# Issue order of the last three pipeline steps in a fused eight-image vision tower

**Trace summary.** How to read it: one execution, slowest core, us unless ns; L and a number is a source line. 1 busy time by engine, 2 the same in 40 slices (tenths; PEclk the granted TensorE clock), 3 DMA queues, 4 the chain that set the end, 5 groups by cost and what they waited for, 6 DMA issues and landing times. The chain is left out here.

```text
span 522.9 us, 10421 instructions
## 1 busy us (share of the span) xinstructions
PE 453.3 (87%) x4041; PEld 299.6 (57%) x4041; DVE 392.1 (75%) x729; ACT 246.7 (47%) x329; POOL 67.9 (13%) x119
## 2 busy tenths in 40 slices
PE   5887898789899899989989999998997787878775
PEld 1353366557577567757656775765675554433354
DVE  1355895947996998799699879969967356289977
ACT  1120364174457347445734744563373422258593
POOL 6000101010111102011110201111010010013300
PEclk9997789899999999999999999999999998999999
DMA  3779325156415605541670552144050050000004
GB/s 112 183 155 310 101 71 137 60 124 154 116 50 147 164 33 123 139 127 36 145 178 30 122 135 71 30 94 124 1 124 3 1 121 3 0 2 0 0 21 140
DMA packets 45091, 48.26 MB, mean 92 GB/s; under 512 B 5634, under 2 KB 38148, under 8 KB 45060
## 3 DMA queue, kind: packets, MB, share of 16 engines
q1 hardware_dynamic: 45006, 47.78, 35.5%
q10 hardware_dynamic: 54, 0.05, 0.0%
HBM read 18.03 MB, written 4.21 MB: 43 GB/s over the span
## 5 line engine op out<-in xcount | busy, mean ns | idle before, releaser
L700 DVE TENSOR_REDUCE negm<-score 128x4 f32<-128x1024 f32 x64 | 75.7, 1218 | 17.1 <-PE score L1128 16.0
L913 ACT ACTIVATE pt<-score 128x1024 f32<-128x1024 f32 x64 | 62.1, 1025 | 14.4 <-PE score L1159 13.6
L1083 PE MATMUL bank<-xt,wqkv 128*128 128x256 f32 x256 | 62.4, 393 | 1.6 <-ACT xt L884 1.6
L1083 PEld LDWEIGHTS bank<-xt,wqkv 128*128 128x128 f32 x256 | 47.8, 194 | 14.6 <-issue 7.7
L1128 PE MATMUL score<-ks,qs 96*128 96x256 bf16 x256 | 38.7, 285 | 15.1 <-DMA ks<-parts 7.7
L530 POOL TENSOR_TENSOR hb<-h,bproj 128x512 f32<-128x512 f32 x16 | 20.4, 1273 | 210.5 <-DVE h L744 134.3
L896 ACT ACTIVATE qkf<-bank,bqk 128x256 f32<-128x256 f32 x64 | 26.7, 467 | 30.1 <-PE bank L1083 30.1
L1159 PE MATMUL score<-qs,ks 99*128 99x256 bf16 x256 | 36.4, 280 | 5.0 <-DMA qs<-mt 2.8
L1128 PEld LDWEIGHTS score<-ks,qs 96*128 96x128 bf16 x256 | 22.1, 100 | 30.3 <-DMA ks<-parts 11.2
L918 ACT ACTIVATE kp<-kp,small 128x1024 f32<-128x1024 f32 x16 | 18.4, 1149 | 44.2 <-DVE kp L715 44.2
L1142 PE MATMUL heads_out<-pt,va 128*32 128x256 f32 x512 | 35.6, 397 | 0.0
(11 more groups left out here) (171 smaller groups left out, 854.2 us busy)
## 6 DMA issues: line engine op xcount, KB each, us to landing
qks<-parts SPq DMA_DIRECT2D x48, 256.0 KB, 4.3
xin<-in_x SPq DMA_DIRECT2D x8, 768.0 KB, 5.1
columns<-padded_gray SPq DMA_DIRECT2D x24, 256.0 KB
qs<-parts SPq DMA_DIRECT2D x48, 128.0 KB, 2.5
ks<-parts SPq DMA_DIRECT2D x48, 128.0 KB, 2.5
padded_gray<-gpad SPq DMA_DIRECT2D x8, 258.0 KB, 2.6
out_h<-hall SPq DMA_DIRECT2D x8, 256.0 KB, 2.1
wqkv<-in_L_attn_w_qkv SPq DMA_DIRECT2D x1, 768.0 KB, 6.8
```

The costliest lines, as they stand in the source:

```text
L700: v.tensor_reduce(negm[0][:, t, n:n + 4], score[g % 2][:, :, :].rearrange("p a (b s) -> p (a b) s", b=2), AX.X, ALU.max, negate=True).then ...
L913: a.activation(pt[:, g % 4].rearrange("p h t s -> p h (t s)"), score[g % 2][:, :, :], ACT.Exp).then_inc(exp_done, 1)
L1083: last = mm(dst[:, c * S:(c + 1) * S], wqkv[L][:, kc, col:col + P], xt[:, kc, :], start=(kc == 0), stop=(kc == KC - 1))
```

**Old kernel.**

- median of 3 runs: 526.53 us (525.45 to 529.12)
- profiled execution: 524.72 us, span 522.9 us
- TensorE (PE) busy: 453.3 us, 87%
- VectorE (DVE) busy: 392.1 us, 75%
- ScalarE (ACT) busy: 246.7 us, 47%
- GpSimd (POOL) busy: 67.9 us, 13%
- mean granted TensorE clock: 0.977

**Task.**

```python
h = edges(x)                                                # 8 x 256 tokens x 256
h = h + softmax_attention(layernorm(h), w_qkv0, w_proj0)    # 16 heads of 16; row maximum of the scores subtracted
h = h + layernorm(h) @ ternary(weight)                      # the second layer norm
# the third layer norm, and attention by exponential features:
q, k, v = split(layernorm(h) @ W_qkv + b_qkv)
q_prime = exp(q @ P / s - max(q @ P / s) + eps)             # 64 features a head
k_prime = exp(k @ P / s - max(k @ P / s) + eps)
out = q_prime @ (k_prime.T @ v) / (q_prime @ sum(k_prime))
h = h + out @ W_proj + b_proj
h = h + gated_feed_forward(layernorm(h))                    # all images, after the last one is through the above
```

**Patch.** In step 7 TensorE issues image 7's row-score groups 4 to 7 and `turn_max` right after image 6's ternary product, ahead of image 5's query features, turned key values and heads and of image 6's third layer norm; VectorE takes image 7's maxima and their split ahead of image 5's `key_values` and image 6's third layer norm; ScalarE takes `max_rows` ahead of image 5's `query_exp`. In step 8 VectorE applies image 7's second layer norm ahead of the second half of image 6's `key_max`, ScalarE copies the turned tokens between the two `key_exp`, and TensorE puts the ternary product ahead of image 6's `key_values`. In step 9 image 7's query features stand ahead of its `key_values`, and the first `query_exp` ahead of the copy of that product. The `keep_busy` counts of image 7 change with it: 14 to 11, 14 to 2, and 8 new ones in front of the query features. No arithmetic on data changes.

```diff
--- before.py
+++ after.py
@@ -89,6 +89,11 @@
 def first(b):
 
     return isinstance(b, int) and b == 0
+
+
+def at_end(i):
+
+    return isinstance(i, int) and i >= IMG - 1
 
 
 class Buffer:
@@ -795,23 +800,30 @@
                     values(i, 0)
                 if here[-1]:
                     norm_stats(i - 1, 1)
+                if here[-1] and at_end(i - 1):
+                    norm_apply(i - 1, 1)
                 if here[-2]:
                     key_max(i - 2, 1)
-                if here[-1]:
+                if here[-1] and not at_end(i - 1):
                     norm_apply(i - 1, 1)
                 if here[0]:
                     score_max(i, range(0, 4))
+                if here[0] and at_end(i):
+                    score_max(i, (4, 5))
                 if here[-1]:
                     ternary_residual(i - 1)
+                if here[0] and at_end(i):
+                    score_max(i, (6, 7))
+                    split_max(i, 0)
                 if here[-2]:
                     key_values(i - 2)
                 if here[-1]:
                     norm_stats(i - 1, 2)
-                if here[0]:
+                if here[0] and not at_end(i):
                     score_max(i, (4,))
                 if here[-1]:
                     norm_apply(i - 1, 2)
-                if here[0]:
+                if here[0] and not at_end(i):
                     score_max(i, (5, 6, 7))
                     split_max(i, 0)
                 if here[1]:
@@ -981,6 +993,8 @@
                     heads_turned(i - 1, 0)
                 if here[-2]:
                     key_exp(i - 2, 0)
+                    if here[-1] and at_end(i - 1):
+                        turned(i - 1, 1)
                     key_exp(i - 2, 1)
                 if here[1]:
                     edge_maps(i + 1)
@@ -988,11 +1002,17 @@
                         clip_exponents()
                 if here[0] and first(i - 1):
                     turned_weights()
-                if here[-1]:
+                if here[-1] and not at_end(i - 1):
                     turned(i - 1, 1)
                 if here[-2]:
+                    if at_end(i - 2):
+                        query_exp(i - 2, 0)
                     key_values(i - 2)
-                    query_exp(i - 2, 0)
+                if here[0] and at_end(i):
+                    max_rows(i, 0)
+                if here[-2]:
+                    if not at_end(i - 2):
+                        query_exp(i - 2, 0)
                     query_exp(i - 2, 1)
                 if here[-1]:
                     turned(i - 1, 2)
@@ -1066,7 +1086,7 @@
                 if first(i + k) and site == 0:
                     keep_busy(dst[:, :], 20)
                 if last_image(i + k) and site == 1:
-                    keep_busy(dst[:, :], 14)
+                    keep_busy(dst[:, :], 11)
                 pe.wait_ge(ln_done[site], (i + k) * 2 + 2)
                 turn(xn[site], dst).then_inc(xt_ps[site], 1)
 
@@ -1191,9 +1211,11 @@
             def query_features(i, k, g):
 
                 b = i + k
+                dst = scores[g].fill(pe, i, qexp, 2, g + 1, -k)
                 if g == 0:
+                    if last_image(b):
+                        keep_busy(dst[:, 0, :], 8)
                     pe.wait_ge(mrow_in[1], b * N_MROW[1] + N_MROW[1])
-                dst = scores[g].fill(pe, i, qexp, 2, g + 1, -k)
                 for q in range(4):
                     for j in range(2):
                         last = mm(dst[NF * j:NF * j + NF, q // 2, (q % 2) * S:(q % 2 + 1) * S], pms[:, :],
@@ -1207,7 +1229,7 @@
                 dst = fill("kv", i, kvt_done, 1, 1, -k)
                 pe.wait_ge(v_done[1], b + 1)
                 if last_image(b):
-                    keep_busy(dst[:, :], 14)
+                    keep_busy(dst[:, :], 2)
                 pe.wait_ge(kexp, b * 2 + 2)
                 for half in range(2):
                     for a in range(2):
@@ -1334,28 +1356,38 @@
                     row_scores(i, 0, (0, 1))
                 if here[-1]:
                     turn_tokens(i, -1, 1)
+                if here[-2] and at_end(i - 2):
+                    query_features(i, -2, 0)
+                    query_features(i, -2, 1)
+                if here[-1] and at_end(i - 1):
+                    ternary(i, -1)
                 if here[-2]:
                     key_values(i, -2)
                 if here[0]:
                     row_scores(i, 0, (2, 3))
-                if here[-1]:
+                if here[-1] and not at_end(i - 1):
                     ternary(i, -1)
-                if here[-2]:
-                    query_features(i, -2, 0)
+                if here[0] and at_end(i):
+                    row_scores(i, 0, (4, 5, 6, 7))
+                    turn_max(i, 0, 0)
+                if here[-2]:
+                    if not at_end(i - 2):
+                        query_features(i, -2, 0)
                     turn_key_values(i, -2)
-                    query_features(i, -2, 1)
-                if here[0]:
+                    if not at_end(i - 2):
+                        query_features(i, -2, 1)
+                if here[0] and not at_end(i):
                     row_scores(i, 0, (4, 5))
                 if here[-2]:
                     linear_heads(i, -2)
                 if here[-1]:
                     turn_tokens(i, -1, 2)
-                if here[0]:
+                if here[0] and not at_end(i):
                     row_scores(i, 0, (6, 7))
                 if here[-1]:
                     queries_keys(i, -1, 1, 0)
                     queries_keys(i, -1, 1, 1)
-                if here[0]:
+                if here[0] and not at_end(i):
                     turn_max(i, 0, 0)
                 if here[-2]:
                     turn_heads(i, -2, 1)
```

**Effect.** The edit cost 1.8% of the run time.

The changed kernel took 535.23 us (median of 4 runs, 533.89 to 539.61) against 527.83 us for the kernel before (now the median of 4 runs, 525.45 to 529.36): ratio 1.018, 95% interval 1.0141 to 1.022. Its profiled execution took 534.37 us, with a span of 532.6 us against 522.9.

The account below looks back on a forecast made before the run. In steps 7 to 9 TensorE's issue order, broken by waits for VectorE, was taken to set the end. Sum: 526.5 + 6.8 + 0.7 + 0.2 - 0.75 = 533.4 us, range 529 to 537.

Parts of the forecast that it names:

- The turn of the maxima blocks TensorE.: Step 7: turn_max waits for the split at 377.4 us, and TensorE idles some 5 us between row groups and before it.
- Image 6's queries and keys start 7.3 us late; 0.5 comes back, and 6.8 us of order stay.: Step 7: queries and keys at 384.3 us, 7.3 late; max turn and small DMA wait already behind give back 0.5.
- The idle stretch may bring the clock down: 0.7 more.: Step 7: TensorE's idle stretch may lower its clock, as in a later stretch at 0.51, costing 0.7 us more.
- The loss is carried to the end.: After step 7: everything follows in order, so some 6.8 us of the delay stay.
- Step 8: 0.2 worse.: Step 8: ternary product ends 1.3 us sooner, but VectorE's next norm statistics stand behind image 6's key values; net 0.2 us worse.
- Step 9: a gain of 0.75.: Step 9: one query exponential runs early beside the key-value product; heads start at about 445.2 instead of 445.96 us.
- strongest way to the other side: Step-7 delay absorbed, as early row maxima let step 8 start scores on time; only steps 8 and 9 gains remain: about 525 us.

**Why the prediction was right in direction and wrong in two of its terms.**

The main cause: in step 7 TensorE, which works in a fixed order, was made to wait for image 7's row maxima ahead of work that was ready, and its clock fell in that wait. From image 7's first row scores to its first column scores the kernel took 19.22 us before and 28.54 us after: 5.96 us more by order and 3.36 us more by the clock. Step 7's reorder alone took 28.73 us there and made the kernel 1.4% slower (534.61 us, interval of the ratio 1.0099 to 1.0183), where the whole change made it 1.8% slower (1.0141 to 1.022) and, run again, 1.7% (1.0109 to 1.0228); the intervals overlap.

The medians are 7.4 us apart, 535.23 and 527.83, and the two profiled executions 9.7, because that of before (524.72 us) lies 3.1 us under its median and that of after (534.37) 0.9. The forecast of 6.9 us more came close to the 7.4, but that is no proof of its terms: as the traces have them, the term for the clock was far too small and the one for step 9 had the wrong sign.

Point by point:

- **"The turn of the maxima blocks TensorE."** Right. Eight reductions of 1.2 us with a 0.7 us addition among them end at 376.5 us, the split at 377.4, and the turn began at 377.51; the prediction had 377.4. TensorE waited 0.88, 0.52 and 3.23 us, together 4.6 where the prediction had some 5. With the turn put back to its old place, and the row scores left early, image 5's heads began 2.2 us sooner.
- **"Image 6's queries and keys start 7.3 us late; 0.5 comes back, and 6.8 us of order stay."** Somewhat too large. With the wait filled with matmuls that nobody reads, so that the clock stayed at 1.00, the stretch was 25.18 us: 5.96 us above before. The queries and keys of image 6 began 18.61 us behind the row scores against 12.12 before, 6.5 us late, and the 0.5 did come back. (The prediction's own 384.3 less 377.07 is 7.2, not 7.3.) The waits add up to this: in that execution 0.88 + 0.52 for a score buffer, 3.19 filled, 1.33 for the second exponential and 0.78 for the copied tokens make 6.70 us; before, 0.28, 0.39 and 0.25 us make 0.92. The difference is 5.8 us.
- **"The idle stretch may bring the clock down: 0.7 more."** This is the step that failed. The cause was right and the size nearly five times too small: 28.54 less 25.18 us is 3.36 us. The prediction named the mechanism but didn't price it by the entries behind the wait. The low clock lasted through image 5's heads, the longest of them: 16 fp32 matmuls took 3.68 us instead of 1.95. Two groups of query features took 1.06 us each instead of 0.63, the turned key values 0.69 instead of 0.44, the turn of image 6's tokens 1.12 instead of 0.63, the turn of the maxima 0.37 instead of 0.28 (each against the kernel with the wait filled). That adds up to 3.4 us. The granted clock was 0.50 from the turn to the heads and 0.57 from there to image 6's queries and keys. In the Trainium skill, "TensorE: Matmul & The Clock Gate", "What's actually happening", TensorE's clock is in one of two states, 2.4 GHz when it has been busy and 1.2 GHz when it has been idle; the trace agrees, with the same 8 matmuls at 0.63 us where 1.00 was granted and at 1.06 us where 0.50 was.
- **"The loss is carried to the end."** Right. From the column scores to step 9 it was 42.17 us before and 42.29 after, from the heads to the gated part 14.02 and 14.00, and from there to the end 62.92 and 62.97. No stretch behind step 7 took up any of the delay. The one that grew shorter, by 0.8 us in step 9 (see below), was as short in the kernel with steps 8 and 9 reordered and no delay in step 7.
- **"Step 8: 0.2 worse."** Close. The earlier norm did bring the ternary product forward, from 24.59 us behind the column scores to 23.31, and the key values ahead of the next norm statistics took it back: VectorE began to copy them at 27.67 us and not at 27.55. With steps 8 and 9 reordered and step 7 as before, column scores to step 9 took 42.16 us against 42.17.
- **"Step 9: a gain of 0.75."** It is there when the low clock spares the new entries, and turns into a loss when it doesn't. With step 9's reorder alone, and the low clock ahead of the new entries as in the kernel before, features to heads took 13.10 us against 13.81, a gain of 0.7. In the changed kernel the stretch took 14.52 us, a loss of 0.7: its eight new keep_busy matmuls took 3.19 us instead of 1.90, and from them to the key-value product the granted clock was 0.66. The prediction has no term for them, nor for where step 9's low clock would fall. Another 0.8 us came back in front of them, which the prediction had not: the features waited 0.93 us for their data and not 1.76. Four executions with step 8's reorder show the short wait, one with it doesn't (2.01 us), and three without it don't. Before and after, the six transfers were issued 3.6 us ahead of step 9's keep_busy matmuls and took 3.96 and 3.97 us to issue, so whether the reorder brings this is open.

The terms of the prediction for step 7 were 6.8 + 0.7 = 7.5 us and they measured 5.96 + 3.36 = 9.3 us. With the loss of 0.7 in step 9 instead of a gain of 0.75 and the 0.8 us of earlier data, and with 0.3 us in the head of the program and 0.1 in step 8, the two spans are 9.7 us apart; the forecast was 6.9. The prediction's strongest way to the other side, that early maxima would let step 8 start its scores on time, did not come: the column scores stand behind image 6's queries and keys on TensorE, and the wait for the maxima's DMA that the change removes was 0.25 us.

What stays open: with steps 8 and 9 reordered and step 7 as before, the kernel was 0.55% faster (523.37 us, ratio 0.9912 to 0.9978), but its one profiled execution shows 0.5 us more in steps 8 and 9, and step 9's reorder alone was within 0.4% either way (0.9956 to 1.0016). Where those 2.9 us come from (0.55% of 527) was not found; the 0.8 us of earlier data and the 0.7 us of step 9 may be parts. That profiled execution was the slowest of ten (526.78 us): its row scores begin 1.6 us later than in the kernel before, and features to heads took 15.17 us, 2.1 more than in three others. Without both it would be at an estimated 523.1 us, near its median, but the profiled execution of before also lies 2.1 us under its median in that comparison (526.86), so this settles nothing. It doesn't touch the main cause, and in the whole change no such gain shows: 535.23 and 535.89 us against 534.61 with step 7's reorder alone. Of the 5.96 us of order, what the turn's place and what VectorE's new order cost was not timed at a held clock. From the waits of the execution with the turn at its old place and the row scores early (0.89, 0.52, 1.11, 1.26, 0.78 and 0.18 us, together 4.74, less the 0.92 of before) about 3.8 us can be estimated for the rest, which leaves some 2.1 for the turn.

**What to carry to other kernels.**

Work put ahead on an engine with a fixed order costs time when its inputs come more slowly than the engine eats them and ready work stands behind it. Before moving a chain like score, maximum, buffer free, next score to the front, ask what its rate is (here 1.2 us a group on VectorE against 0.5 us on TensorE) and what stands ready behind it that now waits. The spread-out order hid that rate behind other work at a cost of 0.9 us of waits; the new one cost 5.96 us. And price an idle stretch of TensorE twice: once for itself, and once for the entries behind it at half the clock, by their full-speed durations, longest first. Here the second part was 3.36 us.

**What the runs showed of the hardware.**

The clock can fall after several waits of which none is long. With the turn of the maxima at its old place and the row scores early, waits of 0.89, 0.52 and 1.11 us with row scores between them were followed by a granted clock of 0.50. The stretch from the query features to the heads:

```profile
375.25:379.18 3.93, 2.67 (x18) 1.39 (x19) 3.57 (x12) 2.23 (x2) 0.04 (x1) 0.50 0.00 0
```

And where in step 9 the low clock falls differs between executions with the same instructions there. The eight keep_busy matmuls took 1.90 us in three kernels (only step 9 reordered; the full change with the wait filled; the full change with the turn at its old place), and 3.19 us in the changed kernel, 3.47 when it was run again and 3.60 with only steps 8 and 9 reordered. The Trainium skill says the like of the slow matmuls at a kernel's start, in "TensorE: Matmul & The Clock Gate", "What's actually happening": the same kernel has more of them in one run and fewer in another. The runs here show such a spread late in the kernel. So a gain of under 1 us that passes through such a place, like the 0.7 us of step 9, can have either sign in a single trace.
